# Gates on GpSimd with broadcast transposes, scalings ahead of the attention products, and a new order of scores and values on TensorE

### What is the reference?

```python
mod = (_silu(c) @ wmod).reshape(B, 6, 1, -1)
sa, ca, ga, sb, cb, gb = (mod[:, i] for i in range(6))
ga = (2 * (ga >= 0) - 1) * jnp.maximum(jnp.abs(ga), 0.25)
gb = (2 * (gb >= 0) - 1) * jnp.maximum(jnp.abs(gb), 0.25)
h = _layernorm(x) * (1 + ca) + sa
x = x + ga * attention(h, W_qkv, b_qkv, W_proj, b_proj)   # 12 distances per token, 16 heads of 16
h = _layernorm(x) * (1 + cb) + sb
x = x + gb * ffn(h, ...)                                  # base + shared + top 2 of 6 experts
```

### What was edited?

Gates: the four small steps that make a gate column move from VectorE to GpSimd, with other constants: half the sign (plus or minus 0.5), times g, floor at 0.125, times 4, times half the sign. The column is no longer written out 128 wide; the transpose reads it with a broadcast (stride 0) operand, and so does the transpose of the silu column, whose widening copy is gone. The second shift and scale stay on VectorE, behind the first product of probabilities and values.

GpSimd: the order of query-key products is changed, the gate steps stand ahead of the last two of them, and the scaling of W_proj, its bias and the two residual biases stand ahead of the products with the values; the scaling of W_base and W_up stands ahead of the second norms.

TensorE: the gate transposes come right after half 0's scores; values (1, 0) are split around half 0's score transposes; half 1's scores follow each other with no values group between them; values (0, 1) come after the shift of half 0's probabilities; the six zero matmuls between the attention matmuls are gone. ScalarE's order follows.

```diff
--- before.py
+++ after.py
@@ -67,7 +67,7 @@
 V_ROUNDS = [(n, n + 4) for n in range(4)]
 P_ROUNDS = [(8, 10), (9, 11)]
 
-QK_P = [(0, 3), (0, 7), (1, 8), (0, 8), (0, 9), (0, 10), (0, 11), (1, 9), (1, 10), (1, 11)]
+QK_P = [(0, 3), (0, 7), (1, 8), (1, 9), (0, 8), (0, 9), (0, 10), (1, 10), (0, 11), (1, 11)]
 QK_V = [(h, k) for h in range(PARTS) for ks in V_ROUNDS for k in ks if (h, k) not in QK_P]
 
 PV_ORDER = [[0, 8, 1, 2, 3, 9, 4, 5, 6, 11, 7], [0, 8, 1, 2, 9, 3, 4, 5, 6, 11, 7]]
@@ -82,7 +82,6 @@
 SPLIT = [1, 0, 2]
 MC = 4 * HALVES
 WARM = 16
-HOLD = 6
 
 
 def build(nc, x, cT, wmod, wmodT, wqkv, bqkv, wproj, bproj, wbase, wdown, wup, rb, circ, sel, mask, maskrow, lower,
@@ -161,12 +160,9 @@
         maskrow_sb = sb("maskrow_sb", [ND, 2, P], BF16)
         cT_sb = sb("cT_sb", [P, HALVES])
         silu = sb("silu", [P, 4, HALVES])
-        silub = sb("silub", [P, HALVES, P])
         modT = sb("modT", [P, 2, 2, HALVES])
         mcols = sb("mcols", [P, MC])
-        gsign = sb("gsign", [P, 2 * HALVES])
-        gabs = sb("gabs", [P, 2 * HALVES])
-        gcols = sb("gcols", [P, 2 * HALVES, P])
+        ghalf, gmag, gfloor, gcol = (sb(n, [P, 2 * HALVES]) for n in ("ghalf", "gmag", "gfloor", "gcol"))
         gates = sb("gates", [P, 2, D])
 
 
...
@@ -357,6 +353,16 @@
                     ins = g_.tensor_tensor(dst[:, :, a:b], queriesT[:, :, h * PW + a:h * PW + b], keys, ALU.mult)
                 ins.then_inc(qkp_done, 1)
 
+            def gate_columns():
+
+
+                g = mcols[:, 0:2 * HALVES]
+                pool.wait_ge(mcols_done, MC)
+                step(g_.tensor_scalar(ghalf[:, :], g, 0.0, 0.5, ALU.is_ge, ALU.subtract))
+                step(g_.tensor_tensor(gmag[:, :], g, ghalf[:, :], ALU.mult))
+                step(g_.tensor_scalar(gfloor[:, :], gmag[:, :], 0.125, 4.0, ALU.max, ALU.mult))
+                g_.tensor_tensor(gcol[:, :], gfloor[:, :], ghalf[:, :], ALU.mult).then_inc(gcols_done, 1)
+
             def pv_products(h, ks):
                 pool.wait_ge(probs_done, h + 1)
                 for k in ks:
@@ -384,23 +390,26 @@
             weights_rest(SPLIT[1])
             weights_rest(SPLIT[2])
             other_norm(3)
-            for h, k in QK_P:
+            for h, k in QK_P[:-2]:
                 qk_product(h, k)
+            gate_columns()
+            for h, k in QK_P[-2:]:
+                qk_product(h, k)
+            pool.wait_ge(gates_done, 1)
+            pool.wait_ge(ld_scaled, 64)
+            gated_bias()
+            residual_bias(0)
+            scale(wproj_sb[:, :, :], HALVES, 0)
+            residual_bias(1)
             pv_products(0, PV_P[:3])
             presum(0)
             pv_products(0, PV_P[3:])
             pv_products(1, PV_P[:3])
-            pool.wait_ge(gates_done, 1)
-            pool.wait_ge(ld_scaled, 64)
-            scale(wproj_sb[:, :, :], HALVES, 0)
             presum(1)
-            gated_bias()
-            residual_bias(0)
             pv_products(1, PV_P[3:])
-            residual_bias(1)
-            second_norm(0)
             scale(wbase_sb[:, :, :], HALVES, 1)
             g_.tensor_tensor(wup_sb[:, :], wup_sb[:, :], gates[0:NG + 1, 1, :], ALU.mult).then_inc(scaled_done, 1)
+            second_norm(0)
             second_norm(1)
             second_norm(2)
 
@@ -530,13 +539,13 @@
             keys_out(0)
             values_out(1, 1)
             scores_out(0)
+            gates_out()
             values_out(1, 0)
             exponentials(0)
+            scores_out(1)
             values_out(0, 0)
-            scores_out(1)
             values_out(0, 1)
             exponentials(1)
-            gates_out()
             attention_out(0)
             attention_out(1)
             attention_out(2)
@@ -605,12 +614,6 @@
                 step(v.reciprocal(silu[:, 2, :], silu[:, 1, :]))
                 v.tensor_tensor(silu[:, 3, :], cT_sb[:, :], silu[:, 2, :], ALU.mult).then_inc(silu_done, 1)
 
-            def silu_wide():
-
-                dve.wait_ge(silu_done, 1)
-                v.tensor_copy(silub[:, :, :], silu[:, 3, :].unsqueeze(2).broadcast_to([P, HALVES, P]))\
-                    .then_inc(silub_done, 1)
-
             def shift_scale():
                 dve.wait_ge(mod_full, 1)
                 v.tensor_copy(modT[:, 0, 0, :], pM[:, 0:HALVES])
@@ -628,23 +631,6 @@
                 dve.wait_ge(mcols_done, MC)
                 v.tensor_copy(modT[:, 1, 0, :], mcols[:, 2 * HALVES:3 * HALVES])
                 v.tensor_scalar(modT[:, 1, 1, :], mcols[:, 3 * HALVES:MC], 1.0, None, ALU.add).then_inc(modT_done, 1)
-
-            def gate_columns():
-
-
-                g = mcols[:, 0:2 * HALVES]
-                dve.wait_ge(mcols_done, MC)
-                v.tensor_scalar(gsign[:, :], g, 0.0, 2.0, ALU.is_ge, ALU.mult).then_inc(gstep_done, 1)
-                dve.wait_ge(gstep_done, 1)
-                v.scalar_tensor_tensor(gabs[:, :], gsign[:, :], -1.0, g, ALU.add, ALU.mult).then_inc(gstep_done, 1)
-                second_shift_scale()
-                dve.wait_ge(gstep_done, 2)
-                v.tensor_scalar(gabs[:, :], gabs[:, :], 0.25, None, ALU.max).then_inc(gstep_done, 1)
-                wide = [P, 2 * HALVES, P]
-                dve.wait_ge(gstep_done, 3)
-                v.scalar_tensor_tensor(gcols[:, :, :], gsign[:, :].unsqueeze(2).broadcast_to(wide), -1.0,
-                                       gabs[:, :].unsqueeze(2).broadcast_to(wide), ALU.add, ALU.mult)\
-                    .then_inc(gcols_done, 1)
 
             def qk_products(h, first, last):
                 dve.wait_ge(const_done, 3)
@@ -788,7 +774,6 @@
             silu_column()
             stats_slots(1)
             negated_means(1)
-            silu_wide()
             shift_scale()
             stats_slots(2)
             negated_means(2)
@@ -802,10 +787,10 @@
             hT_rest(0)
             qk_products(0, 2, NV)
             qk_products(1, 0, NV)
-            gate_columns()
             softmax_front(0)
             softmax_back(0)
             pv_products(0, PV_V[:1])
+            second_shift_scale()
             softmax_front(1)
             pv_products(0, PV_V[1:4])
             softmax_back(1)
@@ -839,11 +824,6 @@
                 for _ in range(WARM):
                     t_.matmul(pS[1][:, :], warm_sb[:, 0:P], warm_sb[:, :], start=True, stop=True)
 
-            def hold_clock():
-
-                for _ in range(HOLD):
-                    t_.matmul(pA[3][:, :], warm_sb[:, 0:P], warm_sb[:, :], start=True, stop=True)
-
             def column(dst, weights, rhs):
 
                 for k in range(HALVES):
@@ -861,9 +841,9 @@
 
             def silu_rows():
 
-                pe.wait_ge(silub_done, 1)
+                pe.wait_ge(silu_done, 1)
                 for k in range(HALVES):
-                    ins = t_.transpose(silu_row[:, k * P:(k + 1) * P], silub[:, k, :], ident)
+                    ins = t_.transpose(silu_row[:, k * P:(k + 1) * P], silu[:, 3, k:k + 1].broadcast_to([P, P]), ident)
                 ins.then_inc(row_full, 1)
 
             def own_transposes(half):
@@ -880,7 +860,7 @@
                 pe.wait_ge(keyq_read, len(KEYQ))
                 pe.wait_ge(gcols_done, 1)
                 for n in range(2 * HALVES):
-                    ins = t_.transpose(pG[:, n * P:(n + 1) * P], gcols[:, n, :], ident)
+                    ins = t_.transpose(pG[:, n * P:(n + 1) * P], gcol[:, n:n + 1].broadcast_to([P, P]), ident)
                 ins.then_inc(gates_full, 1)
 
             def norm_transposes(g):
@@ -1092,19 +1072,19 @@
             values(1, 1)
             scores(0, P_ROUNDS[0])
             scores(0, P_ROUNDS[1]).then_inc(scores_full, 1)
-            values(1, 0)
+            gate_rows()
+            values(1, 0, 0, 1)
             score_transposes(0)
+            values(1, 0, 1, 2)
             for ks in V_ROUNDS:
                 scores(1, ks)
-            values(0, 0)
             scores(1, P_ROUNDS[0])
             scores(1, P_ROUNDS[1]).then_inc(scores_full, 1)
-            values(0, 1)
+            values(0, 0)
             score_transposes(1)
             shift_probs(0)
-            gate_rows()
+            values(0, 1)
             attend(0, PV_ORDER[0][:5])
-            hold_clock()
             shift_probs(1)
             attend(0, PV_ORDER[0][5:])
             attend(1, PV_ORDER[1][:3])
```

More of the change, by code:

```diff
@@ L196, in build @@
         ld_score, ld_scaled, ld_ffn, stored = (sem(n) for n in ("ld_score", "ld_scaled", "ld_ffn", "stored"))
[L197 to L200, removed]
+        expc_done, silu_done, mod_full, modT_done, row_full = (sem(n) for n in (
+            "expc_done", "silu_done", "mod_full", "modT_done", "row_full"))
+        mcols_done, gcols_done, gates_full, gates_done, scaled_done, xb_done = (sem(n) for n in (
+            "mcols_done", "gcols_done", "gates_full", "gates_done", "scaled_done", "xb_done"))
         const_done, stats_done, nmean_done, nmr_done, rstd_done, xhat_done, xhat_last, xhat2_done = (sem(n) for n in (
```

### What does the profiler show before the change?

One profiled execution on the slowest core, in us unless ns is written; L12 is line 12 of the kernel. 1 busy time (PEld: TensorE's weight loads), 2 busy tenths in 40 slices (PEclk: granted clock), 3 DMA queues, 4 the chain that ended last, 5 costly groups with the idle time before them and its releaser, 6 DMA issues.

```text
span 80.7 us, 1365 instructions; the slowest of 8 cores (76.5 to 80.7 us)
## 1 busy us (share of the span) xinstructions
PE 70.8 (88%) x481; PEld 55.1 (68%) x482; DVE 53.3 (66%) x158; ACT 33.3 (41%) x63; POOL 42.0 (52%) x56
## 2 busy tenths in 40 slices
PE   4994099799999999999999999999999969999910
PEld 1331099578889779647676699869989947688700
DVE  1055300749860793999996909999996396889540
ACT  0613270499679999550522351300030335262200
POOL 2005523069807919949900399639999993400000
PEclk9999755557999999999999999999999999999999
DMA  0989999995410000000000000000000000000060
GB/s 4 187 141 261 301 335 312 288 317 199 117 44 5 0 12 0 0 4 0 8 0 0 0 0 0 0 0 8 0 0 4 0 0 0 0 0 8 7 226 30
DMA packets 5274, 5.69 MB, mean 70 GB/s; under 512 B 1161, under 2 KB 4370, under 8 KB 5266
## 3 DMA queue, kind: packets, MB, share of 16 engines
q1 hardware_dynamic: 4306, 4.54, 19.6%
q10 hardware_dynamic: 960, 1.05, 5.0%
HBM read 5.06 MB, written 0.52 MB: 69 GB/s over the span
## 4 chain that ended last, share of the span: by engine, by line
PE 31%; DVE 19%; POOL 18%; DMA 11%; issue 9%; ACT 6%; SPq 1%; POOLq 1%; DVEq 0%; ACTq 0%
POOL prod L364 11%; DMA circ_sb<-in_circ 11%; DVE prod L655 9%; PE pA L909 8%; PE pS L850 4%; PE pQ L909 4%; POOL xs L342 3%; ACT hT_hi L434 3%; PE pQ L1052 2%; PE pA L874 2%; PE pS L948 2%; PE pQ L1065 2%; POOL prod L372 2%; DVE xhat L575 2%; ACT keys_back L414 2%
## 5 line engine op out<-in xcount | busy, mean ns | idle before, releaser
L364 POOL TENSOR_TENSOR prod<-probs,vals 128x512 f32<-128x512 f32 x8 | 8.8, 1121 | 7.2 <-DVE probs L683 7.2
L697 DVE TENSOR_TENSOR prod<-pS,vals 128x512 f32<-128x512 f32 x15 | 9.1, 683 | 0.0
L357 POOL TENSOR_TENSOR prod<-queriesT,keys_back 128x512 f32<-128x512 f32 (+1 forms) x6 | 7.1, 1202 | 3.0 <-ACT keys_back L414 3.0
L655 DVE TENSOR_TENSOR prod<-pQ,keys_own 128x512 f32<-128x512 f32 x14 | 8.5, 682 | 0.0
L1009 PE MATMUL pQ<-circ_sb,prod 128*128 128x128 f32 x66 | 8.1, 275 | 0.0
L312 POOL TENSOR_TENSOR vareps<-mv,lnc 128x2 f32<-128x2 f32 (+2 forms) x7 | 1.4, 205 | 12.5 <-DVE mv L570 12.5
L1009 PEld LDWEIGHTS pQ<-circ_sb,prod 128*128 128x128 f32 x66 | 7.4, 142 | 0.4 <-DVE prod L697 0.2
L599 DVE TENSOR_TENSOR hT_lo<-pA,hT_hi 128x512 fp32r<-128x512 f32 x6 | 4.1, 692 | 5.2 <-ACT pA L440 5.2
L567 DVE BATCH_NORM_STATS2 bn<-xs 128x6 f32<-128x256 f32 x12 | 4.3, 413 | 4.6 <-DMA xs<-in_x 4.6
L357 POOL TENSOR_TENSOR prod<-queriesT,keys_own 128x512 f32<-128x512 f32 (+1 forms) x5 | 5.8, 1178 | 2.4 <-ACT queriesT L414 2.4
L840 PE MATMUL pS<-warm_sb 128*128 128x512 bf16 x16 | 5.8, 544 | 1.2 <-DVE warm_sb L785 1.2
(11 more groups left out here) (145 smaller groups left out, 174.9 us busy)
## 6 DMA issues: line engine op xcount, KB each, us to landing
xs<-in_x SPq DMA_DIRECT2D x2, 512.0 KB, 10.8
wmodT_sb<-in_wmodT SPq DMA_DIRECT2D x1, 1024.0 KB, 14.1
xs<-in_x SPq DMA_DIRECT2D x2, 256.0 KB, 5.2
wmod_sb<-in_wmod ACTq DMA_DIRECT2D x1, 512.0 KB, 7.9
wqkv_sb<-in_wqkv ACTq DMA_DIRECT2D x2, 256.0 KB, 10.2
wqkv_sb<-in_wqkv SPq DMA_DIRECT2D x1, 256.0 KB, 10.8
wproj_sb<-in_wproj SPq DMA_DIRECT2D x1, 256.0 KB
wbase_sb<-in_wbase SPq DMA_DIRECT2D x1, 256.0 KB
```

What stands on the lines that cost most here:

```text
L357: ins = g_.tensor_tensor(dst[:, :, a:b], queriesT[:, :, h * PW + a:h * PW + b], keys, ALU.mult)
L364: g_.tensor_tensor(prod[h][k][:, :].rearrange("p (a d) -> p a d", d=DH), probs[h][:, k, :].unsqueeze(2).broadcast_to([P, PH, DH]), values_ ...
L655: v.tensor_tensor(prod[h][k][:, :].rearrange("p (a t) -> p a t", a=HALVES), pQ[:, :, h * PW:(h + 1) * PW], keys, ALU.mult).then_inc(qkv_do ...
L697: v.tensor_tensor(prod[h][k][:, :].rearrange("p (a d) -> p a d", d=DH), pr.unsqueeze(2).broadcast_to([P, PH, DH]), values_at(h, k), ALU.mult)\
```

### How fast was the old version?

| | |
|---|---|
| time, median of 3 runs | 82.43 us (81.14 to 82.48) |
| the profiled execution's own time | 82.5 us |
| its span on the slowest core (core 0) | 80.7 us |
| spans of the 8 cores | 76.5 to 80.7 us |
| mean granted TensorE clock, core 0 | 0.937 |
| PE (TensorE matmul) busy | 70.8 us, 88% |
| DVE (VectorE) busy | 53.3 us, 66% |
| POOL (GpSimd) busy | 42.0 us, 52% |
| ACT (ScalarE) busy | 33.3 us, 41% |
| chain of waits that ended last, by engine | PE 31%, DVE 19%, POOL 18%, DMA 11%, issue 9%, ACT 6% |

### Did it help?

Change in run time: -2.7%.

| | before | after |
|---|---|---|
| time, median of 20 runs | 82.07 us (81.14 to 82.60) | 80.34 us (78.95 to 82.00) |
| ratio, after to before | | 0.9734, 95% interval 0.9674 to 0.9793 |
| spans of the 8 cores, profiled execution | 76.5 to 80.7 us | 74.9 to 78.5 us |
| PE, DVE, ACT, POOL busy, slowest core | 70.8, 53.3, 33.3, 42.0 us | 70.3, 52.6, 33.5, 42.8 us |

The change is faster by 2.7%, with an interval from 2.1 to 3.3%. The ratio leaves out the executions in which a die was slowed; the two medians of 20 alone give 0.979. The time lies inside the forecast range, but the gain is larger than the 1.2 us of the sum: 1.7 us between the medians, and 2.2 us by the ratio (2.7% of 82 us).

The account below looks back on a forecast made before the run. TensorE, nearly always busy, was taken to bound the kernel from first scores to projections. Gains of 0.74 + 0.4 + 0.1, about 1.2 us, from before's 81.14 to 82.48 us gave 80.9 us, range 79.6 to 82.1 us.

Parts of the forecast that it names:

- the 1.2 us of the sum: Forecast gain for the whole kernel: 0.74 us of TensorE's idle time, 0.4 us on TensorE's order, 0.1 us on VectorE.
- The scaling of W_proj and the bias sums in GpSimd's idle time ahead of the first probabilities: Ahead of the second-norm transposes: normalisation ends about 2 us earlier, but TensorE gains only its idle 0.74 us.
- The new order of values and scores on TensorE: Around the softmaxes: second softmax starts about 0.5 us sooner; 0.4 us counted together with real work replacing the zero matmuls.
- real work in place of the zero matmuls: Between TensorE's attention matmuls: real work runs where 1.24 us of zero matmuls stood; shares 0.4 us with the new order.
- the gate work off VectorE: VectorE loses about 1.1 us of gate work at 40.6 us, but its softmax waits for score transposes anyway: 0.1 us.
- The zero matmuls filled a wait, in which real work now runs: On TensorE between the attention matmuls: the zero matmuls (1.24 us) are not needed, as real work takes their wait.
- the way to the other side: Strongest way to a slower kernel, 84.2 us: gate steps delay scores, clock falls without zero matmuls; slower had chance 0.09.
- The other half of that way: Four chained small GpSimd steps delay half 0's last product, and with it every score and softmax; part of the 84.2 us.
- the likeliest case: The whole kernel's time stays within 2% of before, chance 0.58.

### Why the forecast held, and why its sum was half of the gain

The kernel went from 82.07 to 80.34 us (ratio 0.973, interval 0.967 to 0.979). On a core with the full clock, the part from the first score mask to the end went from 46.48 to 44.09 us, 2.39 us less. About two thirds of that is the shorter schedule, which is the main cause: TensorE no longer waits behind the late scalings (0.92 us between the first projection and the second-norm transposes), and the second probabilities come sooner (0.60 us). The last third, 0.83 us, comes at the very end, from an instruction fetch that has moved out of the span. Some cores (two of eight in the profiled execution) give 1.66 us back, because the zero matmuls are gone. These are amounts on one core. In the time of the slowest core the parts do not simply add: with the fetch brought back by padding and all else as in the change, it was 81.55 us against 81.82 for the kernel before, no measurable gain. Two of that run's eight profiled cores had the fall of the clock, which costs a core about what the schedule gains it; that this is the reason is argued, not shown.

- **The scaling of W_proj and the bias sums in GpSimd's idle time ahead of the first probabilities, forecast 0.74 us because TensorE waited that long for the second norm: right.** They fitted with 0.70 us to spare (4.6 us of work; the forecast spoke of two scalings, but counted one), the second norm's normalisations ended 2.1 us earlier behind the first projection (forecast about 2), and TensorE's wait ahead of the second-norm transposes went. With these operations put back late alone, an undisturbed core was 0.69 us slower, though the kernel's median of 80.21 us does not show it. The stretch itself gained 0.92 us; 0.27 us of it is paid back earlier, since the moved work runs beside the first softmax, whose 128x32 maximum then takes 1.02 us in place of 0.19. The Trainium skill, "SBUF — State Buffer", section "SBUF: two separate sides", says that VectorE and GpSimd share a pair of ports which the first comer holds for its whole operation, if VectorE's has two inputs in SBUF or runs in a two-port mode. By that rule the maximum, with both inputs in SBUF, waits for GpSimd's sum, and the trace agrees: the sum ended at 39.58 us and the maximum at 39.63 (core 0; 41.56 and 41.61 on core 4).
- **The new order of values and scores on TensorE, forecast 0.4 us together with real work in place of the zero matmuls, and the gate work off VectorE, forecast 0.1 us: right in their sum, which measured 0.60 us up to the second probabilities.** The second softmax starts 0.51 us sooner (forecast about 0.5). But the parts are larger and of both signs. With the old order of values and scores put back alone, the second probabilities came 1.03 us later than in the change and the kernel took 82.63 us, against 82.21 for the kernel before beside it. That run's kernel, with the gates early but the old order, is 0.43 us behind the kernel before at that point, close to the 0.41 us that the gate transposes take on TensorE ahead of the first softmax; no run moves them, or VectorE's gate work, alone, so that part is argued. In the kernel before VectorE waited 1.84 us for the second score transposes; now it does not wait there.
- **"The zero matmuls filled a wait, in which real work now runs": this failed.** The six zero matmuls ahead of the shift of half 1's probabilities were taken out as no longer needed. The real work runs, and behind it TensorE still idles 1.05 us, because the second probabilities come later than its work ends. On two of the eight profiled cores the granted clock then fell to its 1.2 GHz level, and the matmuls up to the first projection took 7.00 us in place of 5.34; on the other six, with the same idle time, it did not. With the zero matmuls put back alone, all eight cores stayed at 2.4 GHz there, and the mean span of all cores was 75.7 us, against 78.0 for the kernel before in the same set and 76.6 for the change in another. The forecast had the clock only as the way to the other side. The other half of that way, four small gate steps on GpSimd that delay half 0's last product and with it every score, did not come: the steps took 1.16 us there (core 0), and TensorE started half 0's last scores 4.34 us behind the masks, against 4.36 before. The Trainium skill, "TensorE: Matmul & The Clock Gate", Part 1, says that the throttled state is the default and that activity releases it; the trace agrees, as the fall came 2 us behind the idle stretch on core 3 and on no core where six matmuls filled it.
- **The end of the kernel, not in the sum: the term that was missing.** Behind VectorE's last operation an undisturbed core gains 0.83 us (2.32 us in place of 3.15) with no changed work. VectorE's program became five instructions shorter, and an 8 KB instruction fetch no longer falls among the last stores. Five instructions of padding brought it back (3.1 to 3.5 us from VectorE's last operation to the end, in place of 2.3), and 18 instructions of padding took it out of the kernel before, which then needed 81.05 us in place of 81.82.

So the sum of 1.2 us met 1.5 us of schedule and left out 0.83 us at the end, and, on some cores, the clock. That the time still fell into the range, 0.6 us from the expected 80.9, is in part luck: one thing left out worked for it and the other against it. The range held, but the likeliest case, within 2%, did not: the gain was over 2%, which had a chance of 0.33.

### What carries over to other kernels?

Before a wait on TensorE is credited to other work, follow the engine that ends it: if that does not come sooner, the wait stays, and filler that kept the clock up should stay too. Look at the last microseconds of a kernel for an instruction packet among the stores; where there is one, a few cheap instructions more or fewer on that engine can be worth as much as a change of the work (here 0.8 us). When GpSimd work is moved into idle time, check which small VectorE operations it now runs beside.

### What did the runs show of the hardware?

- TensorE's instruction packets are 16 KB; those of the queue of the other engines are 8 KB, and two of them fit VectorE, 129 instructions apart: in the kernel before, one came behind its 58th recorded instruction (on seven of eight cores) and one behind its 187th, of 188; in the changed kernel VectorE records 183, and the second is not in the span. On the eight cores of the kernel before the packet at the end took 0.31 to 0.67 us, but the end came 0.8 us later or more. The Trainium skill, "Runtime: NRT & Kernel Launch", section "Instruction fetch mechanics", tells of 16 KiB blocks whose fetch is mostly hidden; here only TensorE's packets were 16 KB, and the one at the end was not hidden. That VectorE is the engine is shown by the two runs with waits; why the end comes later by more than the packet lasts stays open.
- A transpose that reads one column with stride 0 costs nothing extra: the two silu transposes took 0.42 us each in either form, and the four gate transposes, at the full clock, 0.27 us each.
- A copy of two columns on VectorE took 1.02 to 1.03 us beside a GpSimd product, in the change and with late scalings or the old order alike, and 0.16 us where GpSimd was idle.
- In the profiled execution of the change the four cores of die 1 were granted 0.81 of the full clock for 8.5 to 9.1 us, from 25 to 27 us on. On core 4 values matmuls started 0.133 us apart there and 0.120 us apart later. No other profiled execution had this level. The Trainium skill names it as a peak-current limit of a die ("TensorE: Matmul & The Clock Gate", Part 1).
